# Two more products split into high and low parts, and value products of 512 columns, in an attention and channel-mix kernel

## The chip, the cores and the metric

The kernel runs on one core of one Trainium2 chip. The metric is the device time of one execution in microseconds (us), from which the median of several runs is given.

## What is computed

For 16 batches of 256 tokens with 128 channels, a layer norm, then causal attention with 16 heads of 64, plus a channel mix of the same normed input, plus the input itself:

```
xn = _layernorm(x)
# attention: 16 heads, D = 64, softmax over masked logits / 8
qkv = einsum('bse,ehd->bshd', xn, qkv_w) + qkv_b
out = einsum('bhqk,bkhd->bqhd', softmax(...), v)  then  einsum('bqhd,hde->bqe', ., out_w) + out_b
# channel mix, x_prev = xn one token earlier
xr = mu_r * x + (1.0 - mu_r) * x_prev
xk = mu_k * x + (1.0 - mu_k) * x_prev
r = sigmoid(xr W_r^T);  k = xk W_k^T
mix = r * (square(relu(k)) W_v^T)
result = x + attention + mix
```

## The kernel before

Everything is float32. A float32 product on TensorE (PE) takes two passes and shows as two records in the profile. Where the kernel writes an operand as a rounded high part and the low rest, both of type float32r, `split_product` (L354) makes the product out of three float32r products of one pass each: high by high, high by low, low by high. Before the change the projections to q, k and v (inputs `xnT_hi`, `xnT_lo`, weights `wq`, `wk`, `wv`) and the output projection (`attnT_hi`, `attnT_lo`, `wo_parts`) are of this kind. Scores, transposes, probabilities by values, and the three products of the channel mix (L396, L397, L400) are plain float32.

The work goes in steps. A batch has four steps, one for each group of four heads, and the engines run the same list of steps, from -4 to the end, each with its own program and its own order written by hand: a fill (steps -4 to -1), batch 0 (0 to 3), a loop over batches 1 to 14, batch 15, and a drain. Step s makes the scores of group s, transposes the probabilities of step s-1, multiplies those of s-2 by v, and projects those of s-3. Below, "step 0" to "step 3" are the four steps of any batch; in batch 0 these are the numbers themselves.

PE's order within a step (L472) is: scores of two head pairs (L413), side job 0, side job 1, output projection (`out_work`, L430), side job 2, four heads of transposes (L427), side job 3, probabilities by values (`pv_work`, L457). Side jobs come from the table `JOBS` (L33): a pair's q and k, a group's v, the channel mix, the transposes of the next input. They write `ps_side[0]` and `ps_side[1]` in turn, and each waits until the job before it in its bank has been emptied by ScalarE (ACT). `out_work` waits for `attnT_split`, which VectorE (DVE) gives with `attnT_lo` (L687).

GpSimd (POOL, L321) normalises the probabilities of heads 1 and 3 of each group (L317), computes `x_step`, `k_act` and the inverse deviation, and at the start splits chunks 2 and 3 of the q, k, v weights and `wo`. DVE adds the mask (L658), normalises heads 0 and 2 (L675), copies the transposes to SBUF and makes the low parts. DVE computes the mixed input `x_mix` (L706) at step 0, and PE uses it at the end of step 1 (`mix_rk`); `k_act` is made at step 2 and used at step 3 (`mix_v`). v's bias is carried through the output projection once, by eight products of one column at step 1 of batch 0 (L487), with `bo_all` behind them on DVE.

Of the kernel before, what the change touches and what calls it, by code (L numbers as in the profile page):

```python
# [10 lines left out]
P = 128  # L11
# [14 lines left out]
GROUP_COLS = GROUP * D  # L26
# [23 lines left out]
CHUNKS = (slice(0, 4), slice(4, 8), slice(8, 12), slice(12, 16))  # L50

# [5 lines left out]
class Step:  # L57
# [14 lines left out]

    def count(self, per_batch, so_far):
        return self.turn * per_batch + (self.c // STEPS) * per_batch + so_far
# [4 lines left out]
    def groups(self):  # L79
        return self.count(STEPS, self.t + 1)  # L80

# [26 lines left out]
def build(nc, x, xT, qkv_w, qkv_b, out_w, out_b, w_r, w_k, w_v, mu_r, mu_k, outT):  # L108
    with ExitStack() as ctx:
# [41 lines left out]
        k_act = sb("k_act", [E, TOKENS])  # L151
        gated = sb("gated", [E, TOKENS])
# [24 lines left out]
        weights_in = sem("weights_in")  # L177
# [24 lines left out]
        mix_done = sem("mix_done")  # L202
        relu_done = sem("relu_done")
        k_act_done = sem("k_act_done")
        gated_done = sem("gated_done")
# [22 lines left out]
        WEIGHT_LOADS, CONSTS = 4, 5  # L228
# [30 lines left out]
        def _(sync):  # L259
            def load_weights():  # L260
                for n, heads in enumerate(CHUNKS):
                    sync.dma_start(wqkv[:, heads, :], qkv_w[:, heads, :]).then_inc(qkv_w_in[n], 16)
                sync.dma_start(wr_sb[:], w_r).then_inc(weights_in, 16)
                sync.dma_start(wk_sb[:], w_k).then_inc(weights_in, 16)
                sync.dma_start(wv_sb[:], w_v).then_inc(weights_in, 16)
                sync.dma_start(wo[:], out_w.rearrange("(c p) e -> p c e", p=P)).then_inc(weights_in, 16)
# [18 lines left out]
        def _(pool):  # L285
# [5 lines left out]
            pool.memset(eps[:], EPS).then_inc(consts_ready, 1)  # L291
            pool.wait_ge(mask_parts, 3)
# [28 lines left out]
            def step_work(s):  # L321
# [15 lines left out]
                norm_head(s, 1)  # L337
                if s.number() in (-1, 0):
                    split_weights(len(CHUNKS) - 1 + s.number())
                if s.number() == 2:  # L340
                    pool.wait_ge(wo_hi_done, 1)
                    pool.tensor_tensor(wo_parts[1][:], wo[:], wo_parts[0][:].bitcast(F32),
                                       ALU.subtract).then_inc(wo_split, 1)
# [4 lines left out]
        def _(pe):  # L348
            pe.wait_ge(y_free, 16)
            for _ in range(WARM_UP):  # L350
                pe.matmul(ps_attn[:, 0:P], y[:, 0:P], y[:, P:TOKENS], start=True, stop=True)  # L351
# [9 lines left out]
            def side_work(s, i):  # L361
# [5 lines left out]
                if last.has_job(n):  # L367
                    wait(pe, side_free[JOBS[last.t][n][0]], last.job(n))
                if kind == "xT":
# [11 lines left out]
                elif kind == "v":  # L381
                    group = what[0]
                    if s.number() is not None and s.number() < STEPS:
                        pe.wait_ge(weights_split[chunk_of((group + 1) * GROUP - 1)], 3)
                    wait(pe, xnT_split, s.count(1, 1))
                    heads = slice(group * GROUP, (group + 1) * GROUP)
                    for b in range(QB):
                        block_tokens = slice(b * P, (b + 1) * P)
                        mm = split_product(out[:, b * GROUP_COLS:(b + 1) * GROUP_COLS],
                                           (xnT_hi[:, block_tokens], xnT_lo[:, block_tokens]),  # L390
                                           [w[:, heads, :] for w in wv])
                elif kind == "mix_rk":
                    wait(pe, mix_done, s.count(1, 1))
# [435 lines left out]
```

## Time and profile before

| | |
|---|---|
| median of 3 runs | 511.88 us (511.8 to 512.62) |
| the profiled execution | 512.31 us, its span 510.5 us |
| PE busy | 503.2 us, 99% |
| PE weight loads busy | 441.9 us, 87% |
| DVE busy | 428.2 us, 84% |
| ACT busy | 435.8 us, 85% |
| POOL busy | 169.1 us, 33% |
| granted TensorE clock | 1.000 |

The span runs from the first to the last instruction; 1.8 us of the execution's own time lie around it. Busy times of PE overlap, since matmuls are pipelined: the distance from one start to the next tells what a product costs in a stream, not its duration.

### The profile page before, as it was taken

How to read it: one execution, taken by the hardware profiler on the slowest of the kernel's cores; microseconds unless marked ns; L12 is line 12 of the kernel's file. 1: busy time of each engine (PE TensorE's matmuls, PEld its weight loads, DVE VectorE, ACT ScalarE, POOL GpSimd, SP SyncE). 2: the span in 40 equal slices, each digit the busy share in tenths (PEclk: the TensorE clock that was granted, in tenths of full speed). 3: DMA queues.
4: the chain of work that ended last, by engine and by line, in shares of the span. 5: the costliest groups of instructions: out<-in, count | busy, mean ns of one | idle time of the engine just before them, and what ended most of it. 6: DMA issues, size and time to landing. Idle time of an engine off the chain costs nothing.

```text
span 510.5 us, 16592 instructions
## 1 busy us (share of the span) xinstructions
PE 503.2 (99%) x4520; PEld 441.9 (87%) x4520; DVE 428.2 (84%) x2266; ACT 435.8 (85%) x1543; POOL 169.1 (33%) x346
## 2 busy tenths in 40 slices
PE   7999999999999999999999999999999999999997
PEld 7888898898898888888898888988988888988986
DVE  5798898898888988887988988988888888888876
ACT  3988988988988988988988888988889889889884
POOL 5552323323233332323323332332423323233221
PEclk9999999999999999999999999999999999999999
DMA  7000010101001010010100001010010100100000
GB/s 212 13 1 3 3 32 0 31 0 30 1 0 31 0 31 0 0 31 0 31 0 12 19 0 31 0 31 0 0 31 0 31 0 0 31 0 21 3 22 11
DMA packets 11599, 8.78 MB, mean 17 GB/s; under 512 B 1472, under 2 KB 11072, under 8 KB 11584
## 3 DMA queue, kind: packets, MB, share of 16 engines
q1 hardware_dynamic: 11008, 8.59, 5.6%
q8 instruction: 7, 0.11, 0.1%
q10 hardware_dynamic: 576, 0.01, 0.1%
q14 instruction: 8, 0.07, 0.0%
HBM read 6.50 MB, written 2.10 MB: 17 GB/s over the span
## 4 chain that ended last, share of the span: by engine, by line
PE 95%; ACT 2%; DVE 2%; issue 1%; POOL 0%; DVEq 0%; POOLq 0%
PE ps_side L357 28%; PE ps_head L413 18%; PE ps_attn L457 17%; PE ps_head L427 16%; PE ps_out L357 9%; PE ps_side L396 1%; PE ps_side L397 1%; ACT probs L577 1%; PE ps_side L400 1%; PE ps_attn L351 1%; PE ps_side L372 1%; ACT qk L552 1%; DVE scores L658 0%; PE ps_out L487 0%; ACT v L557 0%
## 5 line engine op out<-in xcount | busy, mean ns | idle before, releaser
L577 ACT ACTIVATE probs<-scores,neg_top 128x128 f32<-128x128 f32 (+1 forms) x512 | 229.4, 454 | 58.8 <-DVE neg_top L658 58.8
L317 POOL TENSOR_TENSOR probs<-probs,inv_total 128x128 f32<-128x128 f32 (+1 forms) x256 | 124.9, 509 | 297.5 <-DVE inv_total L668 297.5
L658 DVE CUSTOM_DVE_ANT_0 scores<-ps_head,mask 128x128 f32<-128x128 f32 (+1 forms) x512 | 156.9, 353 | 38.9 <-issue 38.8
L552 ACT ACTIVATE qk<-ps_side,bias 128x256 f32<-128x256 f32 x256 | 105.0, 462 | 1.9 <-PE ps_side L357 1.9
L684 DVE COPY probsT<-ps_head 128x384 f32<-128x384 f32 x191 | 97.4, 550 | 7.7 <-PE ps_head L427 4.4
L413 PE MATMUL ps_head<-qk 64*128 64x256 f32 (+1 forms) x1024 | 101.1, 337 | 0.3 <-ACT qk L552 0.3
L577 ACT ACTIVATION_READ_ACCUMULATOR probs<-scores,neg_top 128x1 f32 x512 | 100.4, 196 | 0.0
L413 PEld LDWEIGHTS ps_head<-qk 64*128 64x128 f32 x1024 | 83.2, 187 | 16.8 <-issue 10.4
L457 PE MATMUL ps_attn<-probsT,v 128*64 128x256 f32 x992 | 94.3, 332 | 0.1
L427 PE MATMUL ps_head<-ident,probs 128*128 128x128 f32 x768 | 94.3, 272 | 0.0
L457 PEld LDWEIGHTS ps_attn<-probsT,v 128*64 128x64 f32 x992 | 61.4, 136 | 30.4 <-issue 9.8
L427 PEld LDWEIGHTS ps_head<-ident,probs 128*128 128x128 f32 x768 | 86.0, 141 | 1.8 <-issue 0.2
L675 DVE TENSOR_SCALAR probs<-probs,inv_total 128x128 f32<-128x128 f32 (+1 forms) x256 | 71.7, 322 | 2.9
L357 PE MATMUL ps_side<-xnT_hi,wq_hi 128*128 128x256 f32 x128 | 42.5, 332 | 1.5 <-DVE xnT_lo L724 1.5
L658 DVE DVE_READ_ACCUMULATOR2_ANT neg_top<- 128x1 f32 x512 | 42.6, 83 | 0.0
L687 DVE TENSOR_TENSOR attnT_lo<-ps_attn,attnT_hi 128x512 fp32r<-128x512 f32 x62 | 42.5, 686 | 0.0
L668 DVE RECIPROCAL inv_total<-total 128x2 f32<-128x2 f32 x256 | 39.9, 156 | 1.3 <-ACT probs L577 1.3
L593 ACT CAST attnT_hi<-ps_attn 128x512 fp32r<-128x512 f32 x62 | 36.8, 594 | 3.3 <-PE ps_attn L457 1.3
L357 PE MATMUL ps_side<-wv_hi,xnT_hi 128*128 128x256 f32 x128 | 37.4, 292 | 1.4 <-ACT qk L552 1.4
L357 PE MATMUL ps_out<-attnT_hi,wo_hi 128*128 128x256 f32 x128 | 37.8, 296 | 0.1
L557 ACT COPY v<-ps_side 128x512 f32<-128x512 f32 x64 | 37.1, 579 | 0.0
L357 PE MATMUL ps_side<-xnT_lo,wk_hi 128*128 128x256 f32 x128 | 36.1, 282 | 0.0
(92 smaller groups left out, 844.2 us busy)
## 6 DMA issues: line engine op xcount, KB each, us to landing
x_in<-x SPq DMA_DIRECT2D x16, 128.0 KB, 2.2
x_res<-xT SPq DMA_DIRECT2D x16, 128.0 KB, 2.3
outT<-y SPq DMA_DIRECT2D x16, 128.0 KB, 1.8
wqkv<-qkv_w SPq DMA_DIRECT2D x4, 384.0 KB, 5.8
wo<-out_w SPq DMA_DIRECT2D x1, 512.0 KB, 6.7
mix_wr<-w_r SPq DMA_DIRECT2D x1, 64.0 KB, 6.2
mix_wk<-w_k SPq DMA_DIRECT2D x1, 64.0 KB, 5.8
mix_wv<-w_v SPq DMA_DIRECT2D x1, 64.0 KB, 5.6
```

What stands on the lines that cost most here:

```text
L317: last = pool.tensor_tensor(block_probs, block_probs, inv_total[:, k, b:b + 1].to_broadcast([P, width]), ALU.mult)
L357: mm = pe.matmul(out, weights[a], acts[b], start=first and n == 0, stop=last and n == len(parts) - 1)
L413: mm = pe.matmul(ps_head[2 * j + n][:, cols], qk[at, pair, b * P:(b + 1) * P], qk[at, pair, TOKENS:TOKENS + (b + 1) * P], start=True, stop ...
L427: mm = pe.transpose(ps_head[k][:, cols], probs[:, u.t % 2, k, cols], ident[:])
L457: mm = pe.matmul(out[at, queries], v[:, b, h * D:(h + 1) * D], probsT[:, u.t % 2, 2 * j + n, cols], start=(b == 0), stop=(b == QB - 1))
L552: last = act.activation(qk[:, p, cols], out[:, cols], ACT.Identity, bias=bias[:, n, p:p + 1])
L577: last = act.activation(probs[:, s.t % 2, k, cols], scores[:, k, cols], ACT.Exp, bias=neg_top[:, k, b:b + 1], scale=-1.0, accum_out=total[ ...
L658: last = dve.tensor_tensor_reduce(scores[:, k, cols], ps_head[k][:, cols], mask[:, cols], -D ** -0.5, HIGHEST, ALU.add, ALU.min, neg_top[: ...
L668: dve.reciprocal(inv_total[:, k, :], total[:, k, :]).then_inc(inv_done, 1)
L675: last = dve.tensor_scalar(block_probs, block_probs, inv_total[:, k, b:b + 1], None, ALU.mult)
L684: dve.tensor_copy(probsT[:, u.t % 2, k, :], ps_head[k][:, 0:CAUSAL]).then_inc(probsT_dve, 1)
L687: dve.tensor_tensor(attnT_lo[:, u.t % 2, cols], out, attnT_hi[:, u.t % 2, cols].bitcast(F32), ALU.subtract).then_inc(attnT_split, 1)
```

## The change

The diff does six things.

1. The channel mix is made by `split_product` from batch 1 on. POOL makes `x_mix_hi` (a product with ones that rounds to float32r) and `x_mix_lo` in step 0, `k_act_hi` and `k_act_lo` in step 2. The three weights are split once: the high parts by ACT in step 2 of batch 0, the low parts by POOL in its step 3, and PE waits for them there. Batch 0 keeps the plain products, though POOL splits its `x_mix` and `k_act` too.
2. A v job covers one block of 128 tokens for eight heads, 512 columns in one product, in place of two blocks for four heads in 256 columns each. A job has three products and not six.
3. In `JOBS`, pair 6 moves from step 2 to step 1, and the third v job from step 1 to step 2.
4. The first input: ACT makes `xnT_hi` straight away, DVE takes `xnT_lo` from PSUM and then copies `xnT`. Chunk 1's high weights are made by ACT, not DVE. The products of zeros ahead are 10 and then 4 behind the first transposes, where there were 12.
5. v's bias: the eight products stand in four places of steps 0 and 1 of batch 0. `wo` is loaded ahead of weight chunk 3, and its low part is made in four pieces.
6. In the drain, the last output projection waits for its two halves one by one, and one `attnT_lo` goes ahead of other DVE work.

```diff
-WARM_UP = 12
+WARM_UP = (10, 4)
+V_BIAS_PAIRS = {(0, 0): (0, 1), (0, 1): (2, 3, 4), (1, 0): (5, 6), (1, 1): (7,)}
+V_HEADS = HEADS // 2
+V_COLS = V_HEADS * D
 JOBS = ((("qk", 2), ("qk", 3), ("v", 0), ("v", 1)),
-        (("qk", 4), ("qk", 5), ("v", 2), ("mix_rk",)),
-        (("qk", 6), ("qk", 7), ("v", 3), ("xT",)),
+        (("qk", 4), ("qk", 5), ("qk", 6), ("mix_rk",)),
+        (("qk", 7), ("v", 2), ("v", 3), ("xT",)),
         (("qk", 0), ("qk", 1), ("mix_v",)))
...
@@ sync @@
                 for n, heads in enumerate(CHUNKS):
+                    if n == len(CHUNKS) - 1:
+                        sync.dma_start(wo[:], out_w.rearrange("(c p) e -> p c e", p=P)).then_inc(wo_in, 16)
                     sync.dma_start(wqkv[:, heads, :], qkv_w[:, heads, :]).then_inc(qkv_w_in[n], 16)
...
@@ gpsimd, step_work @@
                 if s.t == 2 and s.batch():
                     wait(pool, relu_done, s.count(1, 1))
                     pool.tensor_tensor(k_act[:], k_relu[:], k_relu[:], ALU.mult).then_inc(k_act_done, 1)
+                    pool.tensor_tensor(k_act_hi[:], k_relu[:], k_relu[:], ALU.mult).then_inc(k_act_done, 1)
...
                 norm_head(s, 1)
+                if s.t == 0 and s.batch():
+                    wait(pool, mix_done, s.count(1, 1))
+                    pool.tensor_tensor(x_mix_hi[:], x_mix[:], ones[:].unsqueeze(2).to_broadcast([E, 2, TOKENS]),
+                                       ALU.mult).then_inc(x_mix_hi_done, 1)
+                    wait(pool, x_mix_hi_done, s.count(1, 1))
+                    pool.tensor_tensor(x_mix_lo[:], x_mix[:], x_mix_hi[:].bitcast(F32),
+                                       ALU.subtract).then_inc(x_mix_split, 1)
+                if s.t == 2 and s.batch():
+                    wait(pool, k_act_done, s.count(2, 2))
+                    pool.tensor_tensor(k_act_lo[:], k_act[:], k_act_hi[:].bitcast(F32),
+                                       ALU.subtract).then_inc(k_act_split, 1)
+                if s.number() == 3:
+                    for n, w in enumerate((wr_sb, wk_sb, wv_sb)):
+                        pool.wait_ge(mix_w_hi_done, n + 1)
+                        pool.tensor_tensor(mix_w[n][1][:], w[:], mix_w[n][0][:].bitcast(F32),
+                                           ALU.subtract).then_inc(mix_w_split, 1)
                 if s.number() in (-1, 0):
                     split_weights(len(CHUNKS) - 1 + s.number())
...
@@ tensor, side_work @@
                 elif kind == "v":
...
-                    for b in range(QB):
-                        block_tokens = slice(b * P, (b + 1) * P)
-                        mm = split_product(out[:, b * GROUP_COLS:(b + 1) * GROUP_COLS],
-                                           (xnT_hi[:, block_tokens], xnT_lo[:, block_tokens]),
-                                           [w[:, heads, :] for w in wv])
+                    block_tokens = slice(b * P, (b + 1) * P)
+                    mm = split_product(out[:], (xnT_hi[:, block_tokens], xnT_lo[:, block_tokens]),
+                                       [w[:, heads, :] for w in wv])
                 elif kind == "mix_rk":
...
+                    else:
+                        wait(pe, x_mix_split, s.count(1, 1))
+                        for n in range(2):
+                            mm = split_product(out[:, n * TOKENS:(n + 1) * TOKENS], [w[:] for w in mix_w[n]],
+                                               (x_mix_hi[:, n, :], x_mix_lo[:, n, :]))
                 elif kind == "mix_v":
...
+                        wait(pe, k_act_split, s.count(1, 1))
+                        mm = split_product(out[:, 0:TOKENS], [w[:] for w in mix_w[2]], (k_act_hi[:], k_act_lo[:]))
...
@@ tensor, step_work @@
                 out_work(s)
+                v_bias_work(s, 0)
                 side_work(s, 2)
+                v_bias_work(s, 1)
                 for k in range(GROUP):
                     turn_head(s, k)
                 side_work(s, 3)
-                if s.number() == 1:
...
-                    for p in range(PAIRS):
-                        mm = pe.matmul(ps_out[:, 0:1], wo[:, p, :], bias[:, 2, p:p + 1],
-                                       start=(p == 0), stop=(p == PAIRS - 1))
...
+                if s.number() == 3:
+                    pe.wait_ge(mix_w_split, 3)
+                if s.number() == -2:
+                    products_of_zeros(WARM_UP[1])
                 pv_work(s)
...
@@ scalar, step_work @@
+                if s.number() == 2:
+                    act.wait_ge(mix_in, 48)
+                    for n, w in enumerate((wr_sb, wk_sb, wv_sb)):
+                        act.copy(mix_w[n][0][:], w[:]).then_inc(mix_w_hi_done, 1)
...
@@ vector, split_x @@
+                    if s.first_input():
+
+                        dve.tensor_tensor(xnT_lo[:], ps_side[1][:, 0:TOKENS], xnT_hi[:].bitcast(F32),
+                                          ALU.subtract).then_inc(xnT_split, 1)
+                        dve.wait_ge(mask_parts, 3)
+                        dve.tensor_copy(xnT[:, 1:], ps_side[1][:, 0:TOKENS]).then_inc(xnT_done, 1)
...
@@ tensor, out_work @@
+                        if j and u.number() == BATCHES * STEPS - 1:
+
+                            pe.wait_ge(attnT_split, u.groups() + j)
```

On PE the end of the loop's step 1 changes. `ps_head` are the last head's transposes, `ps_side` the channel mix, `ps_attn` the probabilities by values. Before:

```order
L427 MATMUL ps_head<-ident,probs 128x128 x3
L232 REGISTER_ALU
L396 MATMUL ps_side<-x_mix,mix_wr 128x256
L397 MATMUL ps_side<-x_mix,mix_wk 128x256
L457 MATMUL ps_attn<-probsT,v 64x256 x2
L457 MATMUL ps_attn<-probsT,v 64x128 x2
```

With the change, the same place:

```order
L487 MATMUL ps_head<-ident,probs 128x128 x3
L257 REGISTER_ALU
L406 MATMUL ps_side<-x_mix_hi,mix_w_hi 128x256
L406 MATMUL ps_side<-x_mix_lo,mix_w_hi 128x256
L406 MATMUL ps_side<-x_mix_hi,mix_w_lo 128x256
L406 MATMUL ps_side<-x_mix_hi,mix_w_hi 128x256
L406 MATMUL ps_side<-x_mix_lo,mix_w_hi 128x256
L406 MATMUL ps_side<-x_mix_hi,mix_w_lo 128x256
L528 MATMUL ps_attn<-probsT,v 64x256 x2
```

Two plain products have become six split ones between the same neighbours.

On POOL the loop's step 0 grows behind head 1's normalisation. Before, from that pair of instructions to the inverse deviation of step 1:

```order
L317 TENSOR_TENSOR probs<-probs,inv_total 128x128
L317 TENSOR_TENSOR probs<-probs,inv_total 128x256
L232 REGISTER_ALU
L317 TENSOR_TENSOR probs<-probs,inv_total 128x128
L317 TENSOR_TENSOR probs<-probs,inv_total 128x256
L232 REGISTER_ALU
L325 TENSOR_TENSOR var_eps<-mean_var,eps 128x2
```

With the change:

```order
L344 TENSOR_TENSOR probs<-probs,inv_total 128x128
L344 TENSOR_TENSOR probs<-probs,inv_total 128x256
L257 REGISTER_ALU
L368 TENSOR_TENSOR x_mix_hi<-x_mix,ones 128x512
L371 TENSOR_TENSOR x_mix_lo<-x_mix,x_mix_hi 128x512
L257 REGISTER_ALU
L344 TENSOR_TENSOR probs<-probs,inv_total 128x128
L344 TENSOR_TENSOR probs<-probs,inv_total 128x256
```

The two splits stand between head 1 of step 0 and head 3 of the same step, which POOL normalises in step 1.

In batch 0's step 1, PE comes from `qk` 5 to the third side job. Before that job was v 2:

```order
L357 MATMUL ps_side<-wv_hi,xnT_hi 128x256
L357 MATMUL ps_side<-wv_lo,xnT_hi 128x256
L357 MATMUL ps_side<-wv_hi,xnT_lo 128x256
L427 MATMUL ps_head<-ident,probs 128x128 x12
L396 MATMUL ps_side<-x_mix,mix_wr 128x256
L397 MATMUL ps_side<-x_mix,mix_wk 128x256
L487 MATMUL ps_out<-bias,wo 128x1 x8
L413 MATMUL ps_head<-qk 128x256 x2
```

With the change it is pair 6, whose weights are in chunk 3:

```order
L406 MATMUL ps_side<-xnT_hi,wk_hi 128x256
L406 MATMUL ps_side<-xnT_lo,wk_hi 128x256
L406 MATMUL ps_side<-xnT_hi,wk_lo 128x256
L518 MATMUL ps_out<-bias,wo 128x1
L487 MATMUL ps_head<-ident,probs 128x128 x12
L447 MATMUL ps_side<-x_mix,mix_wr 128x256
L448 MATMUL ps_side<-x_mix,mix_wk 128x256
L473 MATMUL ps_head<-qk 128x256 x2
```

The bias products no longer stand between the channel mix and the next scores; one of them is left behind pair 6.

## Rows read from the trace of the kernel before

**Rows 1.** The page's busy shares, and its chain that ended last, by engine.
```profile
...
PE 503.2 (99%) x4520; PEld 441.9 (87%) x4520; DVE 428.2 (84%) x2266; ACT 435.8 (85%) x1543; POOL 169.1 (33%) x346
...
PE 95%; ACT 2%; DVE 2%; issue 1%; POOL 0%; DVEq 0%; POOLq 0%
...
```

**Rows 2.** PE's timeline, a step 1: start us, us, engine, line, operation.
```profile
...
203.53 0.28 PE L357 MATMUL ps_side<-xnT_lo,wq_hi 128*128 128x256 f32 x1
...
206.12 0.28 PE L357 MATMUL ps_side<-wv_hi,xnT_lo 128*128 128x256 f32 x1
...
```

**Rows 3.** PE's timeline, same batch, ends of steps 1, 3 and next 0.
```profile
...
206.24 1.47 PE L427 MATMUL ps_head<-ident,probs 128*128 128x128 f32 x12
...
208.50 1.52 PE L457 MATMUL ps_attn<-probsT,v 128*64 128x256 f32 x16
...
221.21 0.59 PE L400 MATMUL ps_side<-k_act,mix_wv 128*128 128x256 f32 x2
221.64 0.60 PE L427 MATMUL ps_head<-ident,probs 128*128 128x128 f32 x4
...
229.10 1.47 PE L427 MATMUL ps_head<-ident,probs 128*128 128x128 f32 x12
...
231.21 1.52 PE L457 MATMUL ps_attn<-probsT,v 128*64 128x256 f32 x16
...
```

**Rows 4.** Timeline around ps_out's first product in steps 2 and 0.
```profile
...
212.13 0.69 DVE L687 TENSOR_TENSOR attnT_lo<-ps_attn,attnT_hi 128x512 fp32r<-128x512 f32 x1
...
212.88 0.19 PEld L357 LDWEIGHTS ps_out<-attnT_hi,wo_hi 128*128 128x128 f32 x1
...
226.84 0.68 DVE L687 TENSOR_TENSOR attnT_lo<-ps_attn,attnT_hi 128x512 fp32r<-128x512 f32 x1
...
227.58 0.19 PEld L357 LDWEIGHTS ps_out<-attnT_hi,wo_hi 128*128 128x128 f32 x1
...
```

**Rows 5.** Timeline, POOL and DVE, a step 0 into step 1.
```profile
...
199.73 0.98 POOL L317 TENSOR_TENSOR probs<-probs,inv_total 128x128 f32<-128x128 f32 x2 [3.18 <-DVE inv_total L668]
...
201.14 0.55 DVE L675 TENSOR_SCALAR probs<-probs,inv_total 128x128 f32<-128x128 f32 x2
...
202.77 0.29 DVE L658 CUSTOM_DVE_ANT_0 scores<-ps_head,mask 128x128 f32<-128x128 f32 x1 [1.08 <-issue]
...
```

**Rows 6.** Groups by form: shapes, count, busy us, mean ns, idle.
```profile
...
L317 POOL TENSOR_TENSOR probs<-probs,inv_total 128x256 f32<-128x256 f32 x128 | 78.9, 616 | 0.0
...
L342 POOL TENSOR_TENSOR wo_lo<-wo,wo_hi 128x1024 fp32r<-128x1024 f32 x1 | 2.4, 2365 | 0.0
...
```

**Rows 7.** The same view, DVE, 31.0 to 32.95 us; POOL's timeline there.
```profile
...
L675 DVE TENSOR_SCALAR probs<-probs,inv_total 128x128 f32<-128x128 f32 x1 | 1.4, 1366 | 0.0
...
30.23 2.37 POOL L342 TENSOR_TENSOR wo_lo<-wo,wo_hi 128x1024 fp32r<-128x1024 f32 x1
```

**Rows 8.** Timeline, first 9 us, PE.
```profile
...
1.11 5.49 PE L351 MATMUL ps_attn<-y 128*128 128x128 f32 x24 [1.11 <-POOL y L286]
...
8.55 0.36 PE L357 MATMUL ps_side<-xnT_hi,wq_hi 128*128 128x256 f32 x1 [1.52 <-DVE xnT_lo L724]
...
```

**Rows 9.** Timeline, batch 0, steps 0 and 1, POOL and PE.
```profile
...
19.06 0.74 POOL L308 TENSOR_TENSOR wv_lo<-wqkv,wv_hi 128x256 fp32r<-128x256 f32 x1
...
23.00 1.84 PE L487 MATMUL ps_out<-bias,wo 128*128 128x1 f32 x16
...
24.78 1.58 PE L413 MATMUL ps_head<-qk 64*128 64x256 f32 x16
...
```

**Rows 10.** Timeline, batch 0, end of step 3, POOL and PE.
```profile
...
37.09 0.97 POOL L317 TENSOR_TENSOR probs<-probs,inv_total 128x128 f32<-128x128 f32 x2 [1.49 <-DVE inv_total L668]
...
37.85 1.52 PE L457 MATMUL ps_attn<-probsT,v 128*64 128x256 f32 x16
...
```

**Rows 11.** Timeline, last 6 us, DVE and PE.
```profile
...
506.25 0.42 DVE L687 TENSOR_TENSOR attnT_lo<-ps_head,attnT_hi 128x256 fp32r<-128x256 f32 x1 [0.23 <-ACT attnT_hi L632]
...
506.82 0.36 PE L357 MATMUL ps_out<-attnT_hi,wo_hi 128*128 128x256 f32 x1
...
```

More of the change, by code:

```diff
@@ L50 @@
 CHUNKS = (slice(0, 4), slice(4, 8), slice(8, 12), slice(12, 16))
+WO_PIECES = tuple(slice(2 * n, 2 * n + 2) for n in range(PAIRS // 2))
 def chunk_of(head):
@@ L71, in batch, with first_input @@
         return n is None or 0 <= n // STEPS + ahead < BATCHES
+    def first_input(self):
+        return isinstance(self.turn, int) and self.number() < 0
     def count(self, per_batch, so_far):
@@ L151, in build @@
         k_act = sb("k_act", [E, TOKENS])
+        x_mix_hi, x_mix_lo = (sb(f"x_mix_{part}", [E, 2, TOKENS], F32R) for part in ("hi", "lo"))
+        k_act_hi, k_act_lo = (sb(f"k_act_{part}", [E, TOKENS], F32R) for part in ("hi", "lo"))
+        mix_w = [[sb(f"mix_w{n}_{part}", [E, E], F32R) for part in ("hi", "lo")] for n in range(3)]
+        ones = sb("ones", [P, 1])
         gated = sb("gated", [E, TOKENS])
@@ L348, in _, with products_of_zeros @@
         def _(pe):
+            def products_of_zeros(n):
+                for _ in range(n):
+                    pe.matmul(ps_attn[:, 0:P], y[:, 0:P], y[:, P:TOKENS], start=True, stop=True)
             pe.wait_ge(y_free, 16)
-            for _ in range(WARM_UP):
-                pe.matmul(ps_attn[:, 0:P], y[:, 0:P], y[:, P:TOKENS], start=True, stop=True)
+            products_of_zeros(WARM_UP[0])
             pe.wait_ge(consts_ready, CONSTS)
@@ L368, in side_work @@
                     wait(pe, side_free[JOBS[last.t][n][0]], last.job(n))
+                    if s.number() == -1 and JOBS[last.t][n][0] == "xT":
+                        pe.wait_ge(xnT_done, 1)
                 if kind == "xT":
@@ L381, in side_work @@
                 elif kind == "v":
-                    group = what[0]
+                    half, b = what[0] // QB, what[0] % QB
+                    heads = slice(half * V_HEADS, (half + 1) * V_HEADS)
                     if s.number() is not None and s.number() < STEPS:
-                        pe.wait_ge(weights_split[chunk_of((group + 1) * GROUP - 1)], 3)
+                        for c in range(chunk_of(heads.start), chunk_of(heads.stop - 1) + 1):
+                            pe.wait_ge(weights_split[c], 3)
@@ L397, in side_work @@
-                    mm = pe.matmul(out[:, TOKENS:2 * TOKENS], wk_sb[:], x_mix[:, 1, :], start=True, stop=True)
-                elif kind == "mix_v":
-                    wait(pe, k_act_done, s.count(1, 1))
-                    mm = pe.matmul(out[:, 0:TOKENS], wv_sb[:], k_act[:], start=True, stop=True)
+                        pe.wait_ge(mix_done, 1)
+                        pe.wait_ge(mix_in, 48)
+                        pe.matmul(out[:, 0:TOKENS], wr_sb[:], x_mix[:, 0, :], start=True, stop=True)
@@ new lines, in side_work @@
+                        mm = pe.matmul(out[:, TOKENS:2 * TOKENS], wk_sb[:], x_mix[:, 1, :], start=True, stop=True)
+                    else:
[3 more added lines that the diff above has]
+                                               (x_mix_hi[:, n, :], x_mix_lo[:, n, :]))
+                elif kind == "mix_v":
+                    if s.number() is not None and s.number() < STEPS:
+                        pe.wait_ge(k_act_done, 2)
+                        mm = pe.matmul(out[:, 0:TOKENS], wv_sb[:], k_act[:], start=True, stop=True)
+                    else:
+                        wait(pe, k_act_split, s.count(1, 1))
+                        mm = split_product(out[:, 0:TOKENS], [w[:] for w in mix_w[2]], (k_act_hi[:], k_act_lo[:]))
@@ L450, in out_work, with v_bias_work @@
                         mm.then_inc(out_done, 1)
+            def v_bias_work(s, n):
+                for p in V_BIAS_PAIRS.get((s.number(), n), ()):
+                    if p == 0:
+                        pe.wait_ge(wo_in, 16)
+                        pe.wait_ge(bias_in, 16)
+                    mm = pe.matmul(ps_out[:, 0:1], wo[:, p, :], bias[:, 2, p:p + 1], start=(p == 0),
+                                   stop=(p == PAIRS - 1))
+                    if p == PAIRS - 1:
+                        mm.then_inc(v_bias_done, 1)
             def pv_pair(u, j, out, first):
```

76 lines of the change are left out of this document (34 added, 42 removed).

## The prediction

> **What bounds the kernel now.** I read the busy shares and the chain that ended last first. PE is busy for 99% of the span and makes up 95% of the chain [rows 1], and no other engine is over 85%. So what PE's stream loses or gains counts in full, as long as nobody makes PE wait. Then the timeline, for what a product costs inside the stream. From the start of the second product of step 1's run to its last, there are 22 distances in 206.12 - 203.53 = 2.59 us [rows 2]: 0.1177 us for one pass of 256 float32r columns. A pass of a plain float32 product costs more: the mix product of step 3 has two of them, and the next work starts 0.43 us after it [rows 3], so 0.215 us each. Last I looked for the places where PE is just not waiting. There are two. `out_work` loads its first weights at 212.88, 0.06 us after `attnT_lo` has ended at 212.13 + 0.69 = 212.82; in step 0 they are loaded 0.06 us after it too (226.84 + 0.68, and 227.58), and there PE has stood still for it [rows 4]. And DVE, which leads to it, ends its step 0 with head 2's normalisation at 201.69 and starts the next step at 202.77, when the scores are there [rows 5]: a slack of 1.1 us.
>
> **The mix, batches 1 to 15.** The end of step 1 from the first transpose to `pv_work` takes 208.50 - 206.24 = 2.26 us with two plain mix products. The end of step 0 is the same stretch with six float32r products of 256 columns in their place, and takes 231.21 - 229.10 = 2.11 us [rows 3]. That is just what the change makes of step 1, so it gains 0.15. In step 3 a plain product of 0.43 us becomes three of 0.1177 = 0.35, between the same neighbours: 0.08. With 15 batches, 0.23 x 15 = **3.4 us**; of that 0.1 goes, since the last batch's `mix_v` stands in the drain before a wait for other engines, which leaves 3.3 us.
>
> **The 512-column products.** Per batch 24 products of 0.1177 (2.82 us) become 12. No row shows such a product. It cannot stream faster than two products of 256 would without any cost between them, 512 columns at the granted full clock of 2.4 GHz, 0.213 us; and if each column costs what it costs now, it takes 0.235 and nothing is gained. I take 0.215, because a plain product's pass with the same weight load behind it occupies the array for twice the columns and costs that [rows 3]. 12 x 0.215 = 2.58, a gain of 0.24 per batch, 0.06 for each of four jobs. The job that has moved ahead of `out_work` in step 2 cannot bring its gain home: `out_work` already starts as early as `attnT_lo` lets it [rows 4]. Three jobs remain: 0.18 x 16 = **2.9 us**. With 0.235 the term is nothing, with 0.213 and no wait it is 4.3.
>
> The Trainium skill (TensorE: Matmul & The Clock Gate, section Back-to-back issue gap) lists 262 cycles for 256 columns and 518 for 512. At 2.4 GHz this would make the v term 24 x 0.1092 - 12 x 0.2158 = 0.03 us per batch, an estimate from that page, and the whole sum 3 us smaller. The trace has 0.1177 where the page has 0.109, so by the row there is more to save on each product.
>
> **What POOL takes on.** A two-input operation takes 0.616 us for 256 columns and 2.365 for 1024 [rows 6]; in between, 512 columns are 1.2 us. Per batch POOL gets 2 x 1.2 + 2 x 0.61 = 3.6 us more. It is busy for 33% of the span, so the question is only where the work stands. In step 0 head 1's normalisation ends at 199.73 + 0.98 = 200.7 [rows 5]; `x_mix_hi` then runs to 201.9, `x_mix_lo` from about 202.0 to 203.2, and PE needs them some four us later. Head 3's normalisation, behind them in POOL's queue, needs a sum that DVE gives only behind its first work of step 1, which starts at 202.77 [rows 5], so it loses next to nothing. The k_act pair falls into idle time of step 2 likewise. I price POOL's queue at nothing in the steady state.
>
> But DVE is touched. Early on DVE's scaling of 128 columns took 1.366 us: it began while POOL worked on `wo_lo`, from 30.23 to 32.60, and ended just behind it [rows 7]. `norm_head(2)` of DVE begins at 201.14 and will meet `x_mix_hi`. Its first half will wait until 201.9. Between the two POOL operations stands a semaphore wait of POOL on itself, and I expect DVE's second half to slip in there, so that DVE ends at 202.2, before the scores of step 1 at 202.65. Cost: nothing, with 0.45 us left.
>
> The Trainium skill (SBUF — State Buffer, section SBUF: two separate sides) calls this an exclusive lock on a shared pair of ports: whoever starts first holds it for its whole instruction and the other is blocked. The rows agree (1.366 us); the first rival below is what it could do here.
>
> **ACT.** Pair 6 in place of a v job gives it two evictions for one in step 1 and the reverse in step 2, about 0.25 us more in one and less in the other. It is busy for 85%; nothing.
>
> **The fill.** Four things. (a) The first product now starts at 8.55, after `xnT_lo` [rows 8]. Two products of zeros fewer are 0.9 us, and one copy of ACT leaves the path, 0.3; but four products of zeros come in behind the transposes, 8 passes at 5.49 / 24 = 0.23 us. I take 0.7 us of gain. (b) The bias products leave PE's path: 24.78 - 23.00 = 1.8 us [rows 9]. (c) Against it, pair 6 now needs weight chunk 3 in step 1, and POOL splits it behind `x_mix_hi` and `x_mix_lo` of batch 0. That split ends at 19.8 [rows 9]; with 2.5 us more and the earlier start it ends at 21.6, and the two parts that pair 6 needs at 20.9. The third side job of step 1 stood at 20.02: 0.9 later. So step 2's scores come some 1.0 us earlier (1.8 - 0.8). (d) PE waits for `mix_w_split` in step 3. POOL makes these three parts behind head 1's normalisation, which ends at 38.06, 0.2 after PE's `pv_work` at 37.85 [rows 10]. Three operations of 128 columns, 0.37 each, end at 39.2: PE waits 1.3 us, whatever it has gained before. 1.0 - 1.3 = **-0.3 us**, between -1.8 (DVE held up by the pieces of `wo_lo` as well) and +1.2 (if (c) is hidden behind ACT).
>
> **The end.** The last projection starts at 506.82 and waited for the second half of `attnT_lo`, which ended at 506.67 [rows 11]. Its first pair can follow the work before it directly, at 506.54: **0.3 us**.
>
> **Sum.** 3.3 + 2.9 - 0.3 + 0.3 = 6.2 us. The profiled execution took 512.31 us (span 510.5, with 1.8 around it) and becomes 506.1; it stands 0.43 above the median, so the median becomes 511.88 - 6.2 = **505.7 us**, 1.2% faster. A measurement of this kernel can tell about 0.2%, 1 us, from no change.
>
> **Rivals.**
>
> *POOL and DVE in turn (slower).* `x_mix_lo` gets in ahead of DVE's second half. DVE then ends at 203.2 + 0.3 = 203.5 where the scores stand at 202.65, everything DVE does in step 1 shifts by 0.85, and `out_work`, which has no slack [rows 4], hands that to PE. In 15 batches 12.8 us, less the 6.2: 518.5. It decides from an end of DVE's step 0 beyond 202.65. For it: the whole hold-up was seen [rows 7], and 0.45 us is little. Against it: the gap between the two POOL operations, and that DVE is then already waiting. 13%.
>
> *Columns cost the same in a 512-column product.* The v term is gone: 508.6. Only one distance speaks for my 0.215, and from another data type. 9%.
>
> *The fill costs more.* Chunk 3 and the mix weights are late by 3 us in sum, as POOL's queue is full in both steps: 508.7. 4%.
>
> *The gains turn into waits.* PE is faster, but `attnT_lo` or ACT's evictions, tied to the scores, come no sooner, so each step ends when it did: 511.9. What speaks for it is step 2 [rows 4]; against it, most of what PE saves stands behind `out_work`, and ahead of the next scores. 5%.
>
> **Numbers.** My forecast 69%, with its own range 503 to 508.0. Faster by over 0.2% are the forecast and the second and third rival, 82%; the same 5%; slower 13%. The range goes from 503.0 (a v term of 4.3, a fill of +1.2) to 510.0, which takes in the two middle rivals with a fill at its lower bound, and leaves the slow case out.
>
> **What the profile after should show.** v products 0.215 us apart; 2.11 us from transposes to `pv_work` in step 1; DVE's `norm_head(2)` of step 0 at about 1.0 us for both halves in place of 0.55, ending before the next scores; POOL busy some 55 us longer; PE idle for 1.3 us before `pv_work` of batch 0's step 3; no v bias between the mix and step 2's scores. I am wrong if PE waits for `attnT_lo` in step 1, or if v's products stand 0.235 apart.

## The result and the profile after

The change takes 508.88 us at the median of six runs (508.57 to 510.22), the kernel before 512.25 in the same comparison (six runs, 511.8 to 513.25; the forecast started from the 511.88 of three): ratio 0.9939, 95% interval 0.9922 to 0.9956, faster by 0.6% and not by the 1.2% of the forecast. The profiled execution took 510.22 us, with a span of 508.4. In it and in one other of the six the mean granted clock of TensorE was 0.997; they took 1.4 us more than the other four, which had 1.000. Unless I say otherwise, sums below go by runs at 1.000: the change has 508.6 there (eight runs of two comparisons, 508.29 to 509.02).

The head of the page after (total busy, and the chain that ended last by engine):

```profile
span 508.4 us, 16411 instructions
...
PE 500.2 (98%) x4377; PEld 430.5 (85%) x4377; DVE 433.2 (85%) x2264; ACT 434.8 (86%) x1548; POOL 229.1 (45%) x417
...
PE 93%; ACT 2%; POOL 2%; issue 1%; DVE 1%; DMA 1%; SPq 0%; DVEq 0%; POOLq 0%; ACTq 0%
```

PE still makes the time, but POOL, which was hardly in the chain before [rows 1], has 2% of it. Those 2% are in the first 40 us. POOL is busy for 60 us more than before, where the forecast had 55. First the steady state, PE's timeline of the profiled change:

```profile
194.42 1.58 PE L473 MATMUL ps_head<-qk 64*128 64x256 f32 x16
...
207.02 1.47 PE L487 MATMUL ps_head<-ident,probs 128*128 128x128 f32 x12
208.25 0.36 PE L406 MATMUL ps_side<-x_mix_hi,mix_w_hi 128*128 128x256 f32 x1
...
209.13 1.52 PE L528 MATMUL ps_attn<-probsT,v 128*64 128x256 f32 x16
...
212.91 0.39 PE L406 MATMUL ps_side<-wv_hi,xnT_hi 128*128 128x512 f32 x1
213.14 0.39 PE L406 MATMUL ps_side<-wv_lo,xnT_hi 128*128 128x512 f32 x1
213.37 0.40 PE L406 MATMUL ps_side<-wv_hi,xnT_lo 128*128 128x512 f32 x1
...
221.83 0.28 PE L406 MATMUL ps_side<-k_act_hi,mix_w_hi 128*128 128x256 f32 x1
...
222.18 1.47 PE L487 MATMUL ps_head<-ident,probs 128*128 128x128 f32 x12
...
225.03 1.58 PE L473 MATMUL ps_head<-qk 64*128 64x256 f32 x16
```

From the scores of one step 0 (L473) to those of the next, a batch takes 225.03 - 194.42 = 30.61 us; the same distance was 30.87 before. The mix is as forecast: 209.13 - 207.02 = 2.11 us at the end of step 1, 222.18 - 221.83 = 0.35 in step 3 (2.26 and 0.43 in [rows 3]). The products of v, now 512 columns wide, start 0.23 us apart (212.91, 213.14, 213.37), which is two times the 0.1177 of 256 columns [rows 2]: nearly nothing is gained by them. A batch gains 0.15 and 0.08 by the mix and the rest, 0.03, by v: 0.26 in all. Fifteen batches at 0.26 make 3.9 us.

The fill gives back half of it, in PE's timeline of the same execution:

```profile
7.31 0.36 PE L406 MATMUL ps_side<-xnT_hi,wq_hi 128*128 128x256 f32 x1 [0.20 <-DVE xnT_lo L793]
...
20.41 0.36 PE L406 MATMUL ps_side<-xnT_hi,wq_hi 128*128 128x256 f32 x1 [1.53 <-issue]
...
21.34 2.54 PE L487 MATMUL ps_head<-ident,probs 128*128 128x128 f32 x12
...
25.32 1.58 PE L473 MATMUL ps_head<-qk 64*128 64x256 f32 x16
...
39.91 1.52 PE L528 MATMUL ps_attn<-probsT,v 128*64 128x256 f32 x16 [1.43 <-POOL mix_w_lo L380]
41.36 1.58 PE L473 MATMUL ps_head<-qk 64*128 64x256 f32 x16
```

The first product starts at 7.31 in place of 8.55 [rows 8]. Then PE stands still for 1.53 us ahead of pair 6. The trace puts it down to "issue", but pair 6 waits for the q and k parts of weight chunk 3, and POOL, splitting them behind the parts of x_mix, ended `wk_lo` at 19.60 + 0.71 = 20.31:

```profile
15.38 1.04 POOL L368 TENSOR_TENSOR x_mix_hi<-x_mix,ones 128x512 fp32r<-128x512 f32 x1
16.50 1.42 POOL L371 TENSOR_TENSOR x_mix_lo<-x_mix,x_mix_hi 128x512 fp32r<-128x512 f32 x1
...
19.60 0.71 POOL L335 TENSOR_TENSOR wk_lo<-wqkv,wk_hi 128x256 fp32r<-128x256 f32 x1
```

Behind that stand-still twelve transposes take 2.54 us where they take 1.47 elsewhere. The table by stretches has the reason in its third column from the right, the granted clock; above the profiled change, below another execution of the same kernel whose mean clock was 1.000:

```profile
21.00:24.00 3.00, 3.00 (x19) 3.00 (x18) 1.43 (x5) 2.63 (x10) 2.77 (x7) 0.61 0.00 0
24.00:27.00 3.00, 3.00 (x21) 2.15 (x21) 2.28 (x15) 1.58 (x4) 0.00 (x0) 0.83 0.15 44
```

```profile
21.00:24.00 3.00, 3.00 (x25) 2.59 (x25) 2.23 (x8) 2.84 (x11) 2.67 (x6) 1.00 0.00 0
24.00:27.00 3.00, 2.74 (x26) 2.07 (x22) 3.00 (x26) 3.00 (x10) 1.67 (x4) 1.00 0.15 44
```

Between 22 and 24 us the profiled change has a clock of 0.50, the lower of the two levels (1.2 GHz), where the other has the upper one (2.4 GHz), though PE had stood still for 1.48 us there too.

Last, PE waits 1.43 us for the last part of the mix weights. Batch 1's scores start at 41.36, 2.06 us later than the 39.30 of before; in the execution at 1.000 they start at 39.60, 0.30 later. The end gains 0.3: the last projection follows the work before it directly (504.71, 504.83), and the last product starts 3.0 us before the span's end in both. So 3.9 - 2.06 + 0.3 = 2.1 us, the difference of the two spans, 510.5 and 508.4.

### The profile page after: what moved, and what is told of

It is laid out like the page before. It is cut to its first block, busy times and chain, and to the rows that moved or that the text cites. A ratio compares the mean times of both kernels' runs of the same rounds, so it can differ in the third digit from the quotient of the medians.

```text
span 508.4 us, 16411 instructions
## 1 busy us (share of the span) xinstructions
PE 500.2 (98%) x4377; PEld 430.5 (85%) x4377; DVE 433.2 (85%) x2264; ACT 434.8 (86%) x1548; POOL 229.1 (45%) x417
## 4 chain that ended last, share of the span: by engine, by line
PE 93%; ACT 2%; POOL 2%; issue 1%; DVE 1%; DMA 1%; SPq 0%; DVEq 0%; POOLq 0%; ACTq 0%
PE ps_side L406 31%; PE ps_head L473 18%; PE ps_attn L528 17%; PE ps_head L487 16%; PE ps_out L406 9%; ACT probs L646 1%; DMA wqkv<-qkv_w 1%; ACT qk L622 1%; PE ps_side L423 1%; POOL wo_lo L388 1%; POOL probs L344 1%; PE ps_side L528 0%; POOL mix_w_lo L380 0%; DVE scores L725 0%; ACT wo_hi L681 0%
## 5 line engine op out<-in xcount | busy, mean ns | idle before, releaser
L473 PE MATMUL ps_head<-qk 64*128 64x256 f32 (+1 forms) x1024 | 101.1, 337 | 0.3 <-ACT qk L622 0.3
L473 PEld LDWEIGHTS ps_head<-qk 64*128 64x128 f32 x1024 | 83.2, 187 | 17.5 <-issue 11.3
L487 PEld LDWEIGHTS ps_head<-ident,probs 128*128 128x128 f32 x768 | 87.4, 142 | 4.5 <-issue 0.2
L742 DVE TENSOR_SCALAR probs<-probs,inv_total 128x128 f32<-128x128 f32 (+1 forms) x256 | 78.2, 348 | 2.9
L406 PE MATMUL ps_out<-attnT_hi,wo_lo 128*128 128x256 f32 x128 | 36.0, 282 | 0.0
```

Source lines behind the costliest of these rows:

```text
L406: mm = pe.matmul(out, weights[a], acts[b], start=first and n == 0, stop=last and n == len(parts) - 1)
L473: mm = pe.matmul(ps_head[2 * j + n][:, cols], qk[at, pair, b * P:(b + 1) * P], qk[at, pair, TOKENS:TOKENS + (b + 1) * P], start=True, stop ...
L487: mm = pe.transpose(ps_head[k][:, cols], probs[:, u.t % 2, k, cols], ident[:])
L742: last = dve.tensor_scalar(block_probs, block_probs, inv_total[:, k, b:b + 1], None, ALU.mult)
```

## The experiments

Ten kernels derived from the change were run, and the change itself once more, in three comparisons; each comparison has its own runs of the kernel before.

### v in 256 columns again

```
-  mm = split_product(out[:], (xnT_hi[:, block_tokens], xnT_lo[:, block_tokens]), [w[:, heads, :] for w in wv])
+  for q in range(2):
+      quarter = slice(heads.start + q * GROUP, heads.start + (q + 1) * GROUP)
+      mm = split_product(out[:, q * TOKENS:(q + 1) * TOKENS],
+                         (xnT_hi[:, block_tokens], xnT_lo[:, block_tokens]), [w[:, quarter, :] for w in wv])
```

> The change, but with each 512-column product of v made as two products of 256 columns (same job table, same place, same eviction); nothing else differs. Theory: a 512-column product costs 0.232 us in the stream (the distances at 212.91 to 213.60 in the profile of the change), so twelve of them save 24 x 0.1177 - 12 x 0.232 = 0.04 us per batch and this kernel is 0.6 us slower than the change: about 509.5 us where the change had 508.9, ratio to the kernel before 0.995; batch period (scores of step 0 to scores of the next step 0) 30.65 where the change had 30.61. Rival, as the prediction had it: 512-column products save 0.18 us or more per batch: 511.8 us, ratio 0.9995, batch period 30.8.

Measured: 509.7 us (508.84 to 510.62, six runs), ratio 0.9949 (0.9934 to 0.9965). Half of its runs had a clock of 0.997; the other three took 508.84, 508.91 and 508.96, 0.3 above the change. The batch period, from one step 0's scores to the next, is 225.19 - 194.55 = 30.64. The wide products are worth 0.03 us a batch, 0.3 to 0.6 us in all, as this run's theory had it, and not the 2.9 of the forecast. Its profiled execution was one of those at 0.997, and shows the fall of the clock a second time at the same place, again behind a stand-still of PE ahead of pair 6 (1.57 us):

```profile
21.00:24.00 3.00, 3.00 (x17) 3.00 (x17) 1.05 (x4) 2.23 (x9) 2.76 (x6) 0.52 0.00 0
24.00:27.00 3.00, 3.00 (x23) 2.35 (x22) 2.67 (x16) 2.05 (x6) 0.00 (x0) 0.91 0.05 13
```

### The mix in plain products, on TensorE alone

```
   wait(pe, x_mix_split, s.count(1, 1))
-  for n in range(2):
-      mm = split_product(out[:, n * TOKENS:(n + 1) * TOKENS], ...)
+  pe.matmul(out[:, 0:TOKENS], wr_sb[:], x_mix[:, 0, :], start=True, stop=True)
+  mm = pe.matmul(out[:, TOKENS:2 * TOKENS], wk_sb[:], x_mix[:, 1, :], start=True, stop=True)
...
-  mm = split_product(out[:, 0:TOKENS], [w[:] for w in mix_w[2]], (k_act_hi[:], k_act_lo[:]))
+  mm = pe.matmul(out[:, 0:TOKENS], wv_sb[:], k_act[:], start=True, stop=True)
```

> The change, but TensorE makes the channel mix in plain float32 products in all batches (as it does in batch 0), with the same waits; GpSimd still makes all the parts. Theory: the whole of the gain of the steady state is this term, 0.15 + 0.08 = 0.23 us per batch over 15 batches: 3.4 us slower than the change, about 512.3 us, ratio to the kernel before 1.000; transposes to pv_work in step 1 back at 2.26 us, batch period 30.84. Rival: part of it comes back elsewhere (waits for attnT_lo get shorter as TensorE gets slower), so that less than half, under 1.7 us, is lost: 510.5 or less.

Measured: 511.91 us (511.79 to 513.61, eleven runs), ratio 1.0005 (0.9995 to 1.0016). The median of its nine runs at 1.000 is 511.88, 3.3 us above the change's 508.6, and transposes to `pv_work` are back at 208.95 - 206.68 = 2.27 us:

```profile
206.68 1.47 PE L486 MATMUL ps_head<-ident,probs 128*128 128x128 f32 x12
...
208.95 1.52 PE L527 MATMUL ps_attn<-probsT,v 128*64 128x256 f32 x16
```

The mix is the whole steady gain but for the 0.03 us a batch of v. GpSimd still made all the parts here, and the batch periods of 30.82 to 30.85 are those of the kernel before (30.87) but for v: GpSimd's 3.8 us of work per batch cost nothing.

### The two waits of the fill

The first edit leaves out GpSimd's parts of x_mix and k_act in batch 0; the counts that others wait for go down by one.

```
-  if s.t == 0 and s.batch():
+  if s.t == 0 and s.batch() and s.number() != 0:
...
-  if s.t == 2 and s.batch():
+  if s.t == 2 and s.batch() and s.number() != 2:
...
```

> The change without GpSimd's parts of x_mix and k_act in batch 0, which no product reads (batch 0 uses plain ones). Theory: weight chunk 3 is then split 2.4 us earlier, TensorE no longer stands still for 1.5 us ahead of pair 6, and the granted clock, which fell to 0.61 and 0.83 in the windows behind this stand-still, stays up; step 2's scores start at about 22.3 in place of 25.32, and the run gains 1.5 us where the clock had not fallen and 3.1 us where it had: a median of about 507.0, every run at a clock of 1.000. Rival 1: the clock falls whatever comes ahead of it, and only the 1.5 us are gained (507.4, some runs still at 0.997, windows 21 to 27 still below 1). Rival 2: chunk 3 is late for its DMA and for VectorE, not for the place in GpSimd's queue: nothing gained, 508.9.

Measured: 507.73 us (507.54 to 508.11, four runs), ratio 0.9913 (0.9898 to 0.9927). The wait ahead of pair 6 is gone, and no run's clock was under 0.999. But of the 1.5 us only 0.7 arrived. From the first scores to batch 1's it is 39.47 - 9.79 = 29.68 us; in the change, at 1.000, 39.60 - 9.22 = 30.38. ScalarE (ACT) is late next. PE's timeline shows two waits for it, and ACT's own what stands ahead of the second:

```profile
22.97 1.58 PE L474 MATMUL ps_head<-qk 64*128 64x256 f32 x16 [0.33 <-ACT probsT L657]
26.85 0.50 PE L407 MATMUL ps_side<-wv_hi,xnT_hi 128*128 128x512 f32 x1 [0.72 <-ACT qk L623]
```

```profile
24.12 1.08 ACT L682 CAST wo_hi<-wo 128x1024 fp32r<-128x1024 f32 x1
```

ScalarE works without a pause from 18 to 30 us, and its cast of `wo_hi` stands ahead of pair 7's eviction. The expectation of 1.5 us had left ScalarE out.

The second edit moves the other wait to where the parts are first used.

```
-  if s.number() == 3:
-      pe.wait_ge(mix_w_split, 3)
...
+  pe.wait_ge(mix_w_split, 3)
   wait(pe, x_mix_split, s.count(1, 1))
```

> The change with TensorE's wait for mix_w_split moved from batch 0's step 3 (ahead of pv_work) to the mix_rk job of batches 1 to 15, where the parts have long been ready. Theory: pv_work of step 3 starts 1.4 us earlier (after 38.5 in place of 39.91) and the run gains 1.4 us: about 507.5. Rival: step 3's attnT_lo or probsT come no sooner, so pv_work or step 0's scores of batch 1 wait for another engine in its place and under 0.4 us is gained: 508.5 or more.

Measured: 507.02 us (506.76 to 508.92, six runs), ratio 0.9912 (0.9895 to 0.9928). First scores to batch 1's: 38.27 - 9.43 = 28.84 us, 1.54 less than the change. `pv_work` of step 3 starts at 36.82, straight behind the transposes. The wait cost its full 1.4 to 1.5 us. Two of the six runs had a clock of 0.996 or 0.997; the wait ahead of pair 6 was still there.

### Both edits, and wo_hi on GpSimd

The two edits above together, with nothing else:

> The change with both edits of the earlier runs: no parts of x_mix and k_act in batch 0, and the wait for mix_w_split at mix_rk of batch 1. Theory: the two waits are separate, but the first edit alone gave back only half of its 1.5 us, since ScalarE (with the 1.08 us cast of wo_hi ahead of pair 7's eviction) then let TensorE wait for 0.33 and 0.72 us in step 2; so scores of batch 1's step 0 start at 28.2 us after the first scores (28.84 with the later wait alone, 30.34 with neither), and the run takes about 506.3 us at a clock of 1.000. Rival: the full 1.5 of the one and 1.7 of the other add up: 505.5.

Measured: 506.38 us (506.34 to 506.53, four runs), ratio 0.9888 (0.9874 to 0.9902); first scores to batch 1's 37.61 - 9.44 = 28.17. The theory (about 506.3) holds; the rival, that both waits come back in full (505.5), does not.

```
-  act.copy(wo_parts[0][:], wo[:]).then_inc(wo_hi_done, 1)
...
+  for pairs in WO_PIECES:
+      pool.tensor_copy(wo_parts[0][:, pairs, :], wo[:, pairs, :]).then_inc(wo_hi_done, 1)
```

> As both_waits, and wo_hi made by GpSimd in four pieces behind head 3's normalisation, in the 2.65 us in which it idled in step 2, in place of ScalarE's cast of 1.08 us. Theory: ScalarE was the bound of step 2's start, so its waits of 0.33 and 0.72 us go down to the 0.24 that the kernel before has there, and the run gains 0.6 to 0.8 us over both_waits: about 505.6 us, no run with a clock below 0.999. Rival: ScalarE is only just behind, and VectorE or the copies of step 2 take its place: within 0.2 us of both_waits.

Measured: 506.17 us (505.84 to 506.27, four runs), ratio 0.9884 (0.9869 to 0.9898), the fastest version, 5.7 us under the kernel before. But it is 0.2 us, not 0.6 to 0.8, under the one without it. PE's wait of 0.70 us in step 2 went down to 0.23, and step 2 got 0.45 us shorter (29.68 - 22.39 against 30.36 - 22.62). Step 3 then got 0.18 longer, 0.1 of it as a longer wait for `attnT_lo` in `out_work`, and the wait of 0.33 for ACT's `probsT` ahead of step 2's scores stayed. The four pieces did not run in the 2.65 us of idle time either but behind them, at 25.08, since the normalisation ahead of them in GpSimd's queue is itself what GpSimd waits for.

### The v bias at its old place

```
-  V_BIAS_PAIRS = {(0, 0): (0, 1), (0, 1): (2, 3, 4), (1, 0): (5, 6), (1, 1): (7,)}
+  V_BIAS_PAIRS = {(1, 2): tuple(range(8))}
```

with `v_bias_work(s, 2)` behind the last side job of the step.

> The change with all eight bias products at the end of batch 0's step 1, as the kernel before has them. Theory: the pieces cost nothing where they stand (two waits for ScalarE of 0.33 and 0.63 us in step 0, one for GpSimd of 1.5 us in step 1 take them in), while at the end of step 1 they are on the path; step 1's scores start no earlier than 0.2 us, the wait ahead of pair 6 grows, and step 2's scores start 1.7 us later: 510.4 us at a clock of 1.000 (the change has 508.65 there). Rival: step 0 and step 1 get shorter by what the pieces took there, 1.2 us or more, and the run is slower by less than 0.6 us.

Measured: 510.32 us (509.95 to 512.11, twelve runs), ratio 0.9979 (0.9967 to 0.9990); at 1.000 the median is 510.1, 1.5 above the change. Step 0 takes 15.36 - 9.26 = 6.10 us, as with the pieces in it (6.07 in the change at 1.000): the two waits for ACT's evictions are there again, 0.32 and 0.63 us. Step 1 takes 9.70 us against 8.24. The pieces stand in waits and are free there.

### GpSimd and VectorE in turn

My first rival needed GpSimd to hold VectorE up past step 1's scores. In the change, DVE's normalisation of head 2 (two instructions, then the second by itself) and POOL's parts stand like this:

```profile
201.93 0.90 DVE L742 TENSOR_SCALAR probs<-probs,inv_total 128x128 f32<-128x128 f32 x2
...
202.49 0.34 DVE L742 TENSOR_SCALAR probs<-probs,inv_total 128x256 f32<-128x256 f32 x1
...
203.55 0.28 DVE L725 CUSTOM_DVE_ANT_0 scores<-ps_head,mask 128x128 f32<-128x128 f32 x1 [0.71 <-issue]
```

```profile
201.45 1.04 POOL L368 TENSOR_TENSOR x_mix_hi<-x_mix,ones 128x512 fp32r<-128x512 f32 x1
202.57 1.40 POOL L371 TENSOR_TENSOR x_mix_lo<-x_mix,x_mix_hi 128x512 fp32r<-128x512 f32 x1
```

The first half takes 0.64 us and ends at 202.57, just behind `x_mix_hi` at 202.49; the second takes 0.34, as usual, in the gap between `x_mix_hi` and `x_mix_lo`. Then 0.7 us are left. To see what happens without the gap, GpSimd made `x_mix_hi` twice, and then three times, without a wait between the copies:

```
+  if s.number() != 0:
+      pool.tensor_tensor(x_spare[:], x_mix[:], ones[:].unsqueeze(2).to_broadcast([E, 2, TOKENS]), ALU.mult)
   pool.tensor_tensor(x_mix_hi[:], x_mix[:], ones[:].unsqueeze(2).to_broadcast([E, 2, TOKENS]),
                      ALU.mult).then_inc(x_mix_hi_done, 1)
```

> The change, with x_mix_hi made twice by GpSimd (first into a spare tile, with no wait between the two) in batches 1 to 15, so that GpSimd is busy for 2.1 us without a gap where VectorE's normalisation of head 2 wants to run. Theory (my first rival's mechanism): VectorE is held up for the whole length of GpSimd's work; the normalisation, 0.90 us for both halves in the change and ended 0.7 us ahead of step 1's scores, ends at about 204 in place of 202.83, step 1 of VectorE starts 0.3 to 0.7 us late, out_work hands that to TensorE, and the run is 5 to 10 us slower than the change: 514 to 519, batch period 31.0 to 31.3. Rival: VectorE gets in between two instructions of GpSimd even where GpSimd does not wait; the normalisation still ends before 203.4 and the time stays within 0.5 us of the change's 508.9.

Measured: 508.73 us (508.53 to 508.90, five runs), ratio 0.9933 (0.9920 to 0.9946), batch period 30.63. DVE and POOL at the same place:

```profile
200.34 1.70 DVE L746 TENSOR_SCALAR probs<-probs,inv_total 128x128 f32<-128x128 f32 x2
201.97 0.28 DVE L729 CUSTOM_DVE_ANT_0 scores<-ps_head,mask 128x128 f32<-128x128 f32 x1
```

```profile
199.85 1.04 POOL L370 TENSOR_TENSOR x_spare<-x_mix,ones 128x512 fp32r<-128x512 f32 x1
200.85 1.04 POOL L372 TENSOR_TENSOR x_mix_hi<-x_mix,ones 128x512 fp32r<-128x512 f32 x1
```

The hold-up is there, but at no price. The normalisation took 1.70 us in place of 0.90 and ended at 202.04, just behind GpSimd's second copy at 201.89: that used up the 0.71 us of slack and hardly more. VectorE took up the scores 1.00 us after TensorE's first score product (200.97), where the change has 0.98 (202.57 and 203.55).

> The change with x_mix_hi made three times by GpSimd without a wait between them (twice into spare tiles) in batches 1 to 15: 3.1 us of GpSimd without a gap. With two of them VectorE's normalisation of head 2 ended at 202.04, with GpSimd's second instruction (201.89), and step 1's scores were taken up at 201.97: no slack is left. Theory: the third copy holds VectorE until 1.0 us past the scores; step 1 of VectorE starts 1.0 us late, attnT_lo ends late, out_work waits, and the batch period goes from 30.63 to 31.4 or more: 520 us or more. Rival: VectorE gets in at the end of the second instruction in any case, or TensorE has other work to put ahead: under 0.3 us per batch, 513 us at most.

Measured: 509.45 us (508.55 to 510.18, six runs, three of them with a clock of 0.997), ratio 0.9950 (0.9936 to 0.9963), batch period 223.60 - 192.97 = 30.63. This theory fell altogether. GpSimd with three copies in a row, and DVE's two halves by themselves:

```profile
200.00 2.04 POOL L372 TENSOR_TENSOR x_spare<-x_mix,ones 128x512 fp32r<-128x512 f32 x2
202.00 1.09 POOL L374 TENSOR_TENSOR x_mix_hi<-x_mix,ones 128x512 fp32r<-128x512 f32 x1
```

```profile
200.48 0.64 DVE L748 TENSOR_SCALAR probs<-probs,inv_total 128x128 f32<-128x128 f32 x1
```

```profile
201.04 1.14 DVE L748 TENSOR_SCALAR probs<-probs,inv_total 128x256 f32<-128x256 f32 x1
```

The first half ends at 201.12, with GpSimd's first instruction; the second ends at 202.18, with its second; the third instruction holds nothing up. Each instruction of VectorE ended with the one of GpSimd that was running, and did not wait for the one after it, though GpSimd didn't pause. So two halves can lose two instructions of GpSimd here and no more. The gap on which I had counted saves VectorE 0.8 us a batch, which its slack would have covered. No run puts `x_mix_lo` itself, 1.28 us long here, in the place of the second copy. By these rows VectorE would then end at about 202.49 + 1.28 + 0.15 = 203.9, an estimate, 0.4 us past the scores; so the rival is not refuted altogether.

### Is it the standing still that lets the clock fall?

```
+  if s.number() == 1:
+      products_of_zeros(5)
   side_work(s, 2)
```

> The change with five products of zeros (10 passes, some 1.1 us) where TensorE waits 1.5 us for GpSimd ahead of pair 6 in batch 0's step 1. Theory (idle time lets the clock fall): with the wait in place some runs of each kernel had a mean clock of 0.996 or 0.997 and took 1.3 us more (14 of 46), without it none (0 of 12); with the wait filled no run falls below 0.999, and the time stays at the 508.65 of the change's undisturbed runs. Rival (the fall has nothing to do with this wait): about one run in four still has 0.996 or 0.997 and 1.3 us more.

> The change itself once more, beside the two others. Expected by both: 508.6 to 508.9 in the runs with a clock of 1.000, 510.0 to 510.3 in those at 0.996 or 0.997, of which there are one to three; ratio to the kernel before 0.994.

Measured: with zeros 508.43 us (508.27 to 508.57, five runs), ratio 0.9928 (0.9915 to 0.9941), no clock under 0.999. The change again: 508.55 us (508.29 to 510.45, six runs), ratio 0.9943 (0.9928 to 0.9959), two runs at 0.997 with 510.18 and 510.45. Over all comparisons, kernels with the unfilled wait of 1.4 to 1.8 us had a mean clock of 0.996 or 0.997 in 19 of 58 runs, kernels without it or with it filled in 0 of 17. That speaks for the theory but doesn't prove it. The zeros alone had five runs, and at a rate of 19 in 58 five runs without a fall come about by chance once in seven. Most executions go through the same wait with the clock up. And the kernel before, which has no such wait, had the same low mean in 2 of 17, 2 of 17 and 3 of 11 runs. None of those was profiled, so where its clock fell is open, and at its rate of 7 in 45 even 17 runs without a fall are not rare enough (one time in 18) to rule chance out.

## Why the prediction had the sign and missed the size

The forecast was 505.7 us from a sum of 6.2; about 3.4 came (512.25 - 508.88). The sign held, and so did the mechanism of the mix; one term of the sum was far off. It makes 2.4 of the 2.8 us that are missing. Some 0.2 more are the two runs at a clock of 0.997, which lift the median from 508.69 to 508.88.

- **The mix, 3.3 us: right.** The trace has 2.11 and 0.35 us in the places named. Plain products put back cost 3.3 us.
- **The 512-column products, 2.9 us: the step that failed.** I took 0.215 us for one, from a plain float32 pass [rows 3], which is another data type. The trace shows 0.23, and the products alone are worth 0.3 to 0.6 us. The upper bound that I had written down, each column at its old price (0.235), was nearer. The experiment's batch periods give 0.03 to 0.04 us a batch. The Trainium skill (TensorE: Matmul & The Clock Gate, section Back-to-back issue gap) has 262 cycles for 256 columns and 518 for 512, which made the term 0.03 us a batch, an estimate. The ratio agrees with the trace; the cycles are a little low for it, since 0.1177 us are 282 cycles at 2.4 GHz, and 0.232 are 557. My argument that the higher row left more to save took the surplus for a cost per product; it grew with the columns.
- **The fill, -0.3 us: right at the upper clock, in part by luck.** Batch 1's scores came 0.30 later than before (39.60 for 39.30). But the parts differ from mine. The first scores came 0.7 to 1.3 us earlier, by execution, where I had 0.7. Pair 6, late through GpSimd's queue, started 0.3 later than the job in its place before (20.30 for 20.02), where I had 0.9. Step 2's scores came 1.25 us earlier (23.53 for 24.78, forecast 1.0), and the wait for the mix weights took 1.43 (forecast 1.3). What no step of mine had was the clock. In both low executions that were profiled it fell behind the 1.5 us in which PE stood ahead of pair 6, and such runs took 1.4 to 2.0 us more.
- **The v bias, 1.8 us: nearly right.** Undone, it costs 1.5.
- **The end, 0.3 us: right** (504.83 straight behind 504.71, where 0.4 us lay between the two before).
- **The rivals.** The one that took the wide products for no gain, given 9% and 508.6, is what came. GpSimd against VectorE ended where I had put it (0.90 us for the normalisation, ahead of the scores), and the second half got in at the gap, as I had expected. What I did not know is that the hold-up has a bound without the gap too: the runs with two and three copies have 1.70 us, and the time of the change. The Trainium skill (SBUF — State Buffer, section SBUF: two separate sides) has the lock held for one whole instruction. The trace agrees: VectorE's first half, 0.64 us, ended 0.08 behind GpSimd's.

## What to carry to other kernels

Price a wider product by a row of the same data type, and if there is none, take the price per column for the likeliest value, not a lower one. When a stage is full on several engines, a wait removed gives back only its distance to the next one: here 0.7 of 1.5 us, and taking the cast off ScalarE brought only 0.2 more. Put a semaphore wait where the data are first read: one line, moved, was worth 1.5 us. And look at the granted clock behind a stand-still of TensorE: here the low executions lost another 1.4 to 2.0 us, and kernels without the wait, or with it filled, had none of them in 17 runs, which is a hint and not a proof.

## What the runs showed of the hardware

- float32r products of 512 columns start 0.23 us apart and of 256 columns 0.118, at a granted clock of 1.00 in both stretches: the price here is per column.
- TensorE's granted clock showed 0.61 and then 0.83 in the 3 us stretches behind a stand-still of 1.5 us (0.52 and 0.91 in a second profile), with 0.50, its lower level (1.2 GHz), from 22 to 24 us, and was at its upper level (2.4 GHz) again by 27 us. Other executions had the same stand-still and 1.00 throughout. Runs of the change and its variants with a mean of 0.996 or 0.997 took 1.4 to 2.0 us more than those of the same kernel at 1.000; those of the kernel before took about 1 us more.
- A VectorE instruction (SBUF to SBUF, TENSOR_SCALAR) that starts during one of GpSimd's ends just behind it: 0.64 us for 128 columns, 1.14 for 256 where 0.34 is usual. The GpSimd instruction behind that one does not hold it up, even where GpSimd goes on without a wait. Where a VectorE instruction ran at the start of GpSimd's subtraction `x_mix_lo`, that took 1.40 us in place of 1.28.
